# Reading the gather indices from a small copied tile, in two stages of a graph network kernel

## The chip, the cores and the metric

The kernel runs on one core of a Trainium2 chip. The metric is the device time of one execution in microseconds. The core has five engines with instruction streams of their own: PE (TensorE: matmuls and transposes), DVE (VectorE), ACT (ScalarE), POOL (GpSimd) and SP (SyncE, which here only issues DMAs). They work at the same time and keep in step through semaphores.

## The reference, cut to what matters

Two layers of a graph network over N = 12500 nodes with 64 channels and E = 212500 edges, which are sorted by their receiving node `dst`:

```python
h = relu(layernorm(x))
# layer 0: an MLP on each edge, then the maximum over the edges of each receiver
e = concat([h[dst], h[src] - h[dst]])
x = x + segment_max(relu(e @ W1 + b1) @ W2 + b2, dst)
h = relu(layernorm(x))
# layer 1: an MLP with batch norm on each edge, the sum by receiver, an MLP with batch norm on each node
m = concat([h[src], edge_attr]) @ W1a + b1a
m = relu(batchnorm(m)) @ W2a + b2a
out = concat([h, segment_sum(m, dst)]) @ W1b + b1b
x = x + relu(batchnorm(out)) @ W2b + b2b
```

Batch norm needs the statistics over all edges before any edge can go on, so there are passes over the edges with results in HBM between them. `src` is in no order: the row of each sending node has to be gathered, edge by edge.

## The kernel before, in words

The kernel has six stages with a barrier of all engines after each. The edges are padded to 416 blocks of 512 (BLK = 128 partitions x J = 4). Every loop is unrolled when the program is built: `pipeline(engine, steps, unroll, stages)` writes, for each step and each pair (lag, function), the function for the block `step - lag`, so that an engine's list of functions is its order of work. In it r and s are the round and the place in the round, and k = r*U + s is the block. `at_least(engine, semaphore, value)` makes an engine wait; what stands behind on that engine waits too.

- Stage 1 prepares tables for each node, masks, and the transposed sender indices `src_cols` (int32, one column of 128 indices for each block and j). `src_cols` is a piece of the large tile `node_sums`.
- Stage 2 (scope s2) is layer 0 on the edges. A step treats two blocks at once, k of the first and k + 208 of the second half, so there are HB = 208 steps (called blocks below) with U = 4 buffers. POOL gathers 2 x 4 columns of 128 rows from `send_table` into `send_in` (L711). PE transposes the receivers' rows (L738), spreads the mask over the partitions (L741) and transposes the gathered rows (L745). ACT copies the mask out of PSUM (L757). DVE fills each receiver's row over its edges (L794) and adds the gathered row (L802). ACT applies relu (L769), PE multiplies by W2 (L723), DVE takes a running maximum (L785), PE transposes back (L730), ACT copies out (L763), and SP stores (L696). SP also loads the receivers' rows and the masks (L689, L691).
- Stage 3 gathers the maxima at each node's last edge (L851) and does the second layer norm. Its gathers take their indices from a small tile, `node_idx`, which POOL copies from `end_row` (L847).
- Stage 4 (scope s4) is the first half of layer 1 on the edges: NBLK = 416 blocks, U = 8 buffers, H = 4. POOL gathers 4 columns from `norm_table` into the left half of `pairs` (L985), SP loads the edge attributes (L966) and ACT copies them into the right half (L1047). PE transposes (L999), ACT copies out of PSUM (L1041), PE multiplies by W1a (L1006), DVE adds the bias and gathers statistics (L1095, L1098), and SP stores. Every fourth block PE and ACT also take a piece of the node product (L1014 to L1071).
- Stage 5 normalizes and sums by running sum, and stage 6 is the MLP on the nodes.

The waits around the gathers: gather(k) of stage 2 waits until PE has turned block k - 4 (`send_turned`), as it overwrites that buffer; gather(k) of stage 4 waits for `turned` of block k - 8. PE waits for the gathers of a block (`gathered[s]`). ACT's order in a step n of stage 2 is copy_mask(n - 2), rows_out(n - 4), relu(n - 2); in stage 4 it is take_node(n), copy_edge(n - 3), copy(n - 4), copy_node(n - 4), bias_node(n - 8).

Of the kernel before, what the change touches and what calls it, by code (L numbers as in the profile page):

```python
# [20 lines left out]
P = 128  # L21
# [5 lines left out]
I32 = mybir.dt.int32  # L27
# [6 lines left out]
def at_least(eng, semaphore, value):  # L34

    if isinstance(value, int) and value <= 0:
        return
    eng.wait_ge(semaphore, value)


def at_least_apart(eng, semaphore, value, passed):

    at_least(eng, semaphore, value)
    if not isinstance(value, int):
        eng.sem_inc(passed, 1)
# [30 lines left out]
def pipeline(eng, steps, unroll, stages):  # L79

    for step in range(steps + max(lag for lag, _ in stages)):
        for lag, stage in stages:
            if 0 <= step - lag < steps:
                stage((step - lag) // unroll, (step - lag) % unroll)


def gnn_kernel(nc, x, src, dst, edge_attr, W1, b1, W2, b2, W1a, b1a, g1a, be1a, W2a, b2a,
# [5 lines left out]
    J = 4  # L98
# [7 lines left out]
    NBLK = EP // BLK  # L106
    HB = NBLK // 2
# [42 lines left out]
    with stack:  # L150
        def tensor(scope, name, shape, dt=F32):
            return scope.enter_context(nc.sbuf_tensor(name, shape, dt))
# [4 lines left out]
        def sem(name):  # L157
            phase_sems.append(nc.alloc_semaphore(name))
            return phase_sems[-1]
# [27 lines left out]
        src_cols = node_sums[:, src_at:src_at + NBLK * J].bitcast(I32).rearrange("p (k j) -> p k j", j=J)  # L187
# [40 lines left out]
        with ExitStack() as s1:  # L228
# [51 lines left out]
            dst_in, src_in, x_in, w_in, mid_in = (sem(n) for n in ("dst_in", "src_in", "x_in", "w_in", "mid_in"))  # L280
# [367 lines left out]
        with ExitStack() as s2:  # L648
            U = 4
            recv_in = tensor(s2, "recv_in", [P, U, J, 2 * C])  # L650
            mask_in = tensor(s2, "mask_in", [2, U, BLK], BF16)
            send_in = tensor(s2, "send_in", [P, U, J, 2, C])
            mask = tensor(s2, "mask", [P, 2, BLK])
            filled = tensor(s2, "filled", [P, 2, BLK])
            joined = tensor(s2, "joined", [P, 2, BLK])
# [10 lines left out]
            loaded = [sem(f"loaded{i}") for i in range(U)]  # L666
            gathered = [sem(f"gathered{i}") for i in range(U)]
            stored = [sem(f"stored{i}") for i in range(U)]
            (recv_turned, mask_spread, mask_copied, send_turned, fill_done, join_done, hidden_done, msg_done, max_done,
             back_turned, rows_made, w2_clear, w2_in) = (  # L670
                sem(n) for n in ("recv_turned", "mask_spread", "mask_copied", "send_turned", "fill_done", "join_done",
                                     "hidden_done", "msg_done", "max_done", "back_turned", "rows_made", "w2_clear", "w2_in"))
            fill_start = sem("fill_start")
            pool_passed, dve_passed = sem("pool_passed2"), sem("dve_passed2")
# [27 lines left out]
            @block.gpsimd  # L702
            def _(pool):
                nc.gpsimd.memset(w2_twice[:, :], 0.0).then_inc(w2_clear, 1)

                def gather(r, s):
                    k = r * U + s
                    at_least_apart(pool, send_turned, k - U + 1, pool_passed)
                    for t in range(2):
                        for j in range(J):  # L710
                            pool.indirect_dma_start(out=send_in[:, s, j, t, :], out_offset=None, in_=send_table,  # L711
                                                    in_offset=bass.IndirectOffsetOnAxis(ap=src_cols[:, t * HB + k, j:j + 1], axis=0)
                                                    ).then_inc(gathered[s], 16)

                pipeline(pool, HB, U, [(0, gather)])
# [34 lines left out]

            @block.scalar
            def _(act):
                def copy_mask(r, s):
                    k = r * U + s
                    at_least(act, mask_spread, k + 1)
                    at_least(act, max_done, k - 1)
                    nc.scalar.copy(mask[:, s % 2, :], ps_mask[:, :]).then_inc(mask_copied, 1)  # L757

                def rows_out(r, s):
                    k = r * U + s  # L760
                    at_least(act, back_turned, k + 1)
                    at_least(act, stored[s], 16 * r)
                    nc.scalar.copy(max_rows[:, s, :], ps_back[s % 2][:, :, :].rearrange("p j q -> p (j q)")).then_inc(rows_made, 1)  # L763

                def relu(r, s):
                    k = r * U + s
                    at_least(act, join_done, k + 1)
                    at_least(act, msg_done, k - 1)
                    nc.scalar.activation(hidden[:, s % 2, :], joined[:, s % 2, :], ACT.Relu).then_inc(hidden_done, 1)  # L769

                pipeline(act, HB, U, [(2, copy_mask), (4, rows_out), (2, relu)])

            @block.vector
            def _(dve):
# [131 lines left out]
        with ExitStack() as s4:  # L906
            U = 8
            H = U // 2
            edge_in = tensor(s4, "edge_in", [P, U, J, C])
            pairs = tensor(s4, "pairs", [P, U, J, 2 * C])  # L910
            pairs_t = tensor(s4, "pairs_t", [P, 2, BLK])
            hid = tensor(s4, "hid", [P, U // 4, 4, BLK])
            stats = tensor(s4, "stats4", [P, NBLK, 6])
# [19 lines left out]
            loaded = [sem(f"loaded4_{i}") for i in range(U)]  # L933
            gathered = [sem(f"gathered4_{i}") for i in range(U)]
            stored = [sem(f"stored4_{i}") for i in range(U // 4)]
            w_in, turned, copied, multiplied, hid_made, stats_made, root_ready, root_made = (
                sem(n + "4") for n in ("w_in", "turned", "copied", "multiplied", "hid_made", "stats_made", "root_ready", "root_made"))
            edge_copied = sem("edge_copied")
            pool_passed, dve_passed = sem("pool_passed4"), sem("dve_passed4")
            block = s4.enter_context(nc.Block())  # L940
# [38 lines left out]
            @block.gpsimd  # L979
            def _(pool):  # L980
                def gather(r, s):
                    k = r * U + s
                    at_least_apart(pool, turned, k - U + 1, pool_passed)
                    for j in range(J):
                        pool.indirect_dma_start(out=pairs[:, s, j, 0:C], out_offset=None, in_=norm_table,  # L985
                                                in_offset=bass.IndirectOffsetOnAxis(ap=src_cols[:, k, j:j + 1], axis=0)
                                                ).then_inc(gathered[s], 16)

                pipeline(pool, NBLK, U, [(0, gather)])
# [46 lines left out]
            def _(act):  # L1036
# [6 lines left out]
                def copy_edge(r, s):  # L1043
# [2 lines left out]
                    at_least(act, turned, k - U + 1)  # L1046
                    nc.scalar.copy(pairs[:, s, :, C:2 * C], edge_in[:, s, :, :]).then_inc(edge_copied, 1)  # L1047

                def take_node(r, s):
                    if s % NODE_EVERY:  # L1050
                        return
                    i, q = r * (U // NODE_EVERY) + s // NODE_EVERY, s // NODE_EVERY
                    at_least(act, node_turned, i - 1)
                    nc.scalar.copy(node_in[:, q, :], norm_deg[:, bass.ds(i, 1), :].rearrange("p a c -> p (a c)")).then_inc(node_taken, 1)
# [21 lines left out]
                    act.wait_ge(w_multiplied, 2)  # L1076
                    nc.scalar.copy(w_sum[:, :], ps_node_h[:, :]).then_inc(w_ready, 1)

                def take_node_first(r, s):
                    if r == 0 and s == H:  # L1080
                        prepare()
                    take_node(r, s)

                pipeline(act, NBLK, U, [(0, take_node_first), (H - 1, copy_edge), (H, copy), (H, copy_node), (U, bias_node)])
                act.wait_ge(root_ready, 1)
                nc.scalar.activation(sums[:, 3:4], sums[:, 2:3], ACT.Sqrt).then_inc(root_made, 1)

# [328 lines left out]
```

## Time and profile before

| | |
|---|---|
| median of 3 runs | 5918.02 us (5915.79 to 5926.05) |
| profiled execution, its own time | 5918.02 us |
| its span, first to last instruction | 5916.2 us |
| instructions | 34006 |
| busy: PE, DVE, ACT, POOL | 2544.0, 2042.2, 1398.4, 3570.2 us |
| gathers on POOL, stages 2 and 4 | 1664 each, 946 ns each |

A busy time is the sum of the durations of an engine's instructions. The idle time before an instruction is put down to what released it: another engine's instruction, a DMA, "remote" (a semaphore whose sender the profile does not name), or "issue", which is time with nothing waited for that the profile shows. Names of DMAs and tiles in that place can be wrong where a semaphore's number is used again in a later stage. The ends of PE's instructions are modelled, not measured.

### The profile page before, as it was taken

The page shows a single profiled execution, that of the slowest core. Times are in us where ns is not written, and L with a number is a line of the kernel's source. Part 1 is how long each engine was busy: PE and PEld are TensorE (multiplying, and loading weights), DVE is VectorE, ACT ScalarE, POOL GpSimd, SP SyncE. Part 2 cuts the span into 40 slices and gives each one's busy share as a digit, 9 for nine tenths or more (in the row PEclk, how much of TensorE's full clock was granted, in tenths as well). Part 3 has the DMA queues.
Part 4 walks back from the last instruction along what each step waited for, and adds up shares of the span by engine and source line. Part 5 has one row for each costly group of instructions (what it writes and reads, how often), then busy time and mean ns, then how long its engine had stood idle before and what let it go on. Part 6 is the DMA issues. An engine that isn't in the chain of part 4 may idle for free. (4 is left out here: it accounts for less than half of the span.)

```text
span 5916.2 us, 34006 instructions
## 1 busy us (share of the span) xinstructions
PE 2544.0 (43%) x8675; PEld 1514.2 (26%) x8675; DVE 2042.2 (35%) x2739; ACT 1398.4 (24%) x2486; POOL 3570.2 (60%) x3776
## 2 busy tenths in 40 slices
PE   2114444444444444441144444443444444457776
PEld 1012222222222222221022222222222222235555
DVE  5212222222222222224322222222222222269995
ACT  6101111111111111111111111111111111148884
POOL 5666666666666666665566666666666666631112
PEclk9986655666566666665565566566666656668887
DMA  9512222222222222222233333333333333369993
GB/s 356 161 44 66 73 70 68 72 70 70 69 70 74 66 73 71 68 72 50 53 95 91 87 97 87 98 98 87 97 88 98 88 93 93 96 211 420 422 420 130
DMA packets 351133, 696.87 MB, mean 118 GB/s; under 512 B 133445, under 2 KB 190543, under 8 KB 304247
## 3 DMA queue, kind: packets, MB, share of 16 engines
q1 hardware_dynamic: 204908, 558.27, 25.6%
q0 software_dynamic: 119328, 128.91, 10.9%
q10 hardware_dynamic: 26706, 7.50, 0.6%
q8 instruction: 76, 1.25, 0.1%
q14 instruction: 115, 0.94, 0.0%
HBM read 349.70 MB, written 344.74 MB: 117 GB/s over the span
## 5 line engine op out<-in xcount | busy, mean ns | idle before, releaser
L985 POOL DMA_INDIRECT pairs<-norm_table,node_sums x1664 | 1573.8, 946 | 795.7 <-issue 473.4
L711 POOL DMA_INDIRECT send_in<-send_table,node_sums x1664 | 1573.8, 946 | 773.0 <-issue 486.2
L1006 PE MATMUL ps_hid<-pairs_t,w1a 128*128 128x512 f32 x832 | 689.6, 924 | 1146.5 <-issue 667.8
L723 PE MATMUL ps_msg<-hidden,w_twice 128*128 128x512 f32 x416 | 423.0, 1119 | 1338.3 <-issue 919.3
L1095 DVE TENSOR_SCALAR hid<-ps_hid,vec 128x512 f32<-128x512 f32 x416 | 311.7, 749 | 1743.8 <-remote 989.0
L1041 ACT COPY pairs_t<-ps_pairs 128x512 f32<-128x512 f32 x416 | 244.0, 587 | 1640.1 <-DMA recv_edges<-node_sums 1100.7
L794 DVE TENSOR_TENSOR_SCAN filled<-mask,filled,ps_recv 128x512 f32<-128x512 f32 x208 | 266.2, 1280 | 879.9 <-ACT mask L757 712.4
L757 ACT COPY mask<-ps_mask 128x512 f32<-128x512 f32 x208 | 121.9, 586 | 1652.3 <-remote 894.2
L1228 DVE TENSOR_TENSOR_SCAN total<-ps_mask,total,hid 128x1024 f32<-128x1024 f32 x208 | 488.7, 2350 | 49.7 <-PE ps_mask L1178 24.8
L1006 PEld LDWEIGHTS ps_hid<-pairs_t,w1a 128*128 128x128 f32 x832 | 182.8, 273 | 1232.5 <-issue 721.1
L785 DVE TENSOR_TENSOR_SCAN maxima<-mask,maxima,ps_msg 128x512 f32<-128x512 f32 x208 | 266.2, 1280 | 631.7 <-issue 347.3
L723 PEld LDWEIGHTS ps_msg<-hidden,w_twice 128*128 128x128 f32 x416 | 101.2, 302 | 1398.4 <-issue 962.1
L999 PE MATMUL ps_pairs<-ident,pairs 128*128 128x128 f32 x1664 | 367.0, 363 | 198.6 <-ACT pairs L1047 149.4
L999 PEld LDWEIGHTS ps_pairs<-ident,pairs 128*128 128x128 f32 x1664 | 294.1, 193 | 504.0 <-issue 294.0
L1164 POOL DMA_INDIRECT node_sums<-hid_edges,end_idx x100 | 94.6, 946 | 483.1 <-SPq L1149 476.7
L1187 PE MATMUL ps_back<-ident,total 128*128 128x128 f32 x1664 | 287.7, 328 | 143.1 <-DVE total L1228 119.2
L1187 PEld LDWEIGHTS ps_back<-ident,total 128*128 128x128 f32 x1664 | 257.0, 204 | 229.3 <-DVE total L1228 176.8
L1098 DVE BATCH_NORM_STATS2 stats<-hid 128x6 f32<-128x512 f32 x416 | 288.3, 693 | 14.3
L1201 ACT ACTIVATE hid<-hid,shift,gain 128x1024 f32<-128x1024 f32 x208 | 258.0, 1241 | 74.4 <-DMA hid<-hid_edges 74.1
L738 PE MATMUL ps_recv<-ident,recv_in 128*128 128x128 f32 x832 | 207.3, 400 | 144.1 <-DMA mask_in<-same_max 144.1
L769 ACT ACTIVATE hidden<-joined 128x512 f32<-128x512 f32 x208 | 130.9, 629 | 522.2 <-DVE joined L802 272.7
L730 PEld LDWEIGHTS ps_back<-ident,maxima 128*128 128x128 f32 x832 | 183.8, 229 | 231.7 <-issue 230.8
(174 smaller groups left out, 2952.9 us busy)
## 6 DMA issues: line engine op xcount, KB each, us to landing
hid_edges<-hid SPq DMA_DIRECT2D x104, 1024.0 KB
hid<-hid_edges SPq DMA_DIRECT2D x104, 1024.0 KB
hid_edges<-rows SPq DMA_DIRECT2D x104, 1024.0 KB
recv_edges<-node_sums SPq DMA_DIRECT2D x52, 1024.0 KB
recv_in<-recv_edges SPq DMA_DIRECT2D x208, 256.0 KB
max_edges<-max_rows SPq DMA_DIRECT2D x208, 256.0 KB
edge_in<-in_edge_attr_dram SPq DMA_DIRECT2D x415, 128.0 KB
send_in<-send_table,node_sums POOLq DMA_INDIRECT x1664
```

Source lines behind the costliest of these rows:

```text
L711: pool.indirect_dma_start(out=send_in[:, s, j, t, :], out_offset=None, in_=send_table, in_offset=bass.IndirectOffsetOnAxis(ap=src_cols[:, ...
L723: nc.tensor.matmul(ps_msg[:, :], w2_twice[:, :], hidden[:, s % 2, :], start=True, stop=True).then_inc(msg_done, 1)
L785: nc.vector.tensor_tensor_scan(maxima[:, s % 2, :], mask[:, s % 2, :], ps_msg[:, :], maxima[:, 1 - s % 2, BLK - 1:BLK], ALU.min, ALU.max). ...
L794: nc.vector.tensor_tensor_scan(filled[:, s % 2, :], mask[:, s % 2, :], ps_recv[s % 2][:, :], filled[:, 1 - s % 2, BLK - 1:BLK], ALU.min, A ...
L985: pool.indirect_dma_start(out=pairs[:, s, j, 0:C], out_offset=None, in_=norm_table, in_offset=bass.IndirectOffsetOnAxis(ap=src_cols[:, k, ...
L999: mm = nc.tensor.transpose(ps_pairs[s % 2][:, j::J], pairs[:, s, j, :], ident[:, :])
L1006: nc.tensor.matmul(ps_hid[s % 2][:, :], w1a[:, :], pairs_t[:, s % 2, :], start=True, stop=True).then_inc(multiplied, 1)
L1095: nc.vector.tensor_scalar(part, ps_hid[s % 2][:, :], vec[:, 0:1], None, ALU.add).then_inc(hid_made, 1)
L1098: nc.vector.bn_stats(stats[:, bass.ds(k, 1), :].rearrange("p a q -> p (a q)"), part[:, 0:valid]).then_inc(stats_made, 1)
L1187: mm = nc.tensor.transpose(ps_back[h][:, j * P:(j + 1) * P], total[:, s % 2, h * (JS // 2) + j::JS], ident[:, :])
L1201: nc.scalar.activation(part, part, ACT.Relu, bias=shift[:, 0:1], scale=gain[:, 0:1]).then_inc(relu_done, 1)
L1228: nc.vector.tensor_tensor_scan(total[:, s % 2, part], ps_mask[h][:, :], hid[:, s % HR, part], before, ALU.mult, ALU.add).then_inc(sum_done, 1)
```

## The change

In stages 2 and 4 the indices of a few blocks are first copied by ACT into a small tile, and the gathers read their index column from there and no longer from `src_cols`.

- Stage 2: `send_idx` [128, 2, 2, 8]. ACT's new function `copy_idx` stands first in its step; at even s it copies the columns of blocks k and k + 1, for both halves, in one instruction. POOL waits for it (`idx_copied`) ahead of gather(k) with even k, before the wait for `send_turned`.
- Stage 4: `send_idx4` [128, 2, 16]. At s = 0 and 4 ACT copies the columns of four blocks, first in its step; POOL waits for it ahead of gather(k) with k a multiple of 4. `take_node_first` becomes `copy_idx_first`, and take_node stands in the list by itself.

```diff
 # stage 2
+            send_idx = tensor(s2, "send_idx", [P, 2, 2, 2 * J], I32)
...
                 def gather(r, s):
                     k = r * U + s
+                    if s % 2 == 0:
+                        at_least(pool, idx_copied, r * (U // 2) + s // 2 + 1)
                     at_least_apart(pool, send_turned, k - U + 1, pool_passed)
                     for t in range(2):
                         for j in range(J):
+                            col = (s % 2) * J + j
                             pool.indirect_dma_start(out=send_in[:, s, j, t, :], out_offset=None, in_=send_table,
-                                                    in_offset=bass.IndirectOffsetOnAxis(ap=src_cols[:, t * HB + k, j:j + 1], axis=0)
+                                                    in_offset=bass.IndirectOffsetOnAxis(ap=send_idx[:, s // 2, t, col:col + 1], axis=0)
                                                     ).then_inc(gathered[s], 16)
...
+                cols = src_cols[:, :, :].rearrange("p (t k) j -> p t (k j)", t=2)
+                def copy_idx(r, s):
+                    if s % 2 == 0:
+                        nc.scalar.copy(send_idx[:, s // 2, :, :], cols[:, :, bass.ds((r * U + s) * J, 2 * J)]).then_inc(idx_copied, 1)
...
-                pipeline(act, HB, U, [(2, copy_mask), (4, rows_out), (2, relu)])
+                pipeline(act, HB, U, [(0, copy_idx), (2, copy_mask), (4, rows_out), (2, relu)])
 # stage 4
+            send_idx = tensor(s4, "send_idx4", [P, 2, H * J], I32)
...
+                    if s % H == 0:
+                        at_least(pool, idx_copied, r * 2 + s // H + 1)
                     at_least_apart(pool, turned, k - U + 1, pool_passed)
                     for j in range(J):
+                        col = (s % H) * J + j
                         pool.indirect_dma_start(out=pairs[:, s, j, 0:C], out_offset=None, in_=norm_table,
-                                                in_offset=bass.IndirectOffsetOnAxis(ap=src_cols[:, k, j:j + 1], axis=0)
+                                                in_offset=bass.IndirectOffsetOnAxis(ap=send_idx[:, s // H, col:col + 1], axis=0)
                                                 ).then_inc(gathered[s], 16)
...
+                def copy_idx(r, s):
+                    if s % H == 0:
+                        nc.scalar.copy(send_idx[:, s // H, :], cols[:, bass.ds((r * U + s) * J, H * J)]).then_inc(idx_copied, 1)
...
-                def take_node_first(r, s):
-                    if r == 0 and s == H:
+                def copy_idx_first(r, s):
+                    copy_idx(r, s)
+                    if isinstance(r, int) and r == 0 and s == H:
                         prepare()
-                    take_node(r, s)
...
-                pipeline(act, NBLK, U, [(0, take_node_first), (H - 1, copy_edge), (H, copy), (H, copy_node), (U, bias_node)])
+                pipeline(act, NBLK, U, [(0, copy_idx_first), (0, take_node), (H - 1, copy_edge), (H, copy), (H, copy_node), (U, bias_node)])
```

## Rows read from the trace of the kernel before

**Rows 1.** The page: busy us of each engine, and POOL in 40 slices.

```profile
PE 2544.0 (43%) x8675; PEld 1514.2 (26%) x8675; DVE 2042.2 (35%) x2739; ACT 1398.4 (24%) x2486; POOL 3570.2 (60%) x3776
...
POOL 5666666666666666665566666666666666631112
```

**Rows 2.** Busy by stage: us; PE, PEld, DVE, ACT, POOL; PE clock, DMA share, GB/s.

```profile
344.00:2692.00 2348.00, 1000.68 (x3065) 582.41 (x3065) 664.54 (x614) 348.09 (x613) 1573.80 (x1664) 0.63 0.26 69
...
2885.00:5238.00 2353.00, 1000.89 (x2781) 523.32 (x2782) 588.02 (x821) 436.21 (x1133) 1573.80 (x1664) 0.61 0.32 92
```

**Rows 3.** Groups by line, POOL: busy us, mean ns | idle before, releasers.

```profile
L711 POOL DMA_INDIRECT send_in<-send_table,node_sums x1664 | 1573.8, 946 | 773.0 <-issue 486.2 <-remote 286.8
L985 POOL DMA_INDIRECT pairs<-norm_table,node_sums x1664 | 1573.8, 946 | 795.7 <-issue 473.4 <-DMA recv_edges<-node_sums 268.1 <-PE ps_pairs L999 35.8
```

**Rows 4.** Timeline of POOL in stage 2: start, duration, [idle before <-releaser].

```profile
1518.49 0.94 POOL L711 DMA_INDIRECT send_in<-send_table,node_sums  x1 [4.13 <-remote]
1519.74 0.94 POOL L711 DMA_INDIRECT send_in<-send_table,node_sums  x1 [0.30 <-issue]
...
1528.50 0.94 POOL L711 DMA_INDIRECT send_in<-send_table,node_sums  x1 [0.30 <-issue]
...
1552.39 0.94 POOL L711 DMA_INDIRECT send_in<-send_table,node_sums  x1 [4.18 <-remote]
```

**Rows 5.** Timeline of PE in stage 2.

```profile
1507.85 0.39 PE L741 MATMUL ps_mask<-mask_in,sel 2*128 2x512 bf16 x1
1508.17 0.66 PE L745 MATMUL ps_send<-ident,send_in 128*128 128x128 f32 x4
...
1525.13 0.39 PE L741 MATMUL ps_mask<-mask_in,sel 2*128 2x512 bf16 x1
```

**Rows 6.** Timeline of ACT in the same stretch.

```profile
1518.19 0.59 ACT L757 COPY mask<-ps_mask 128x512 f32<-128x512 f32 x1 [14.09 <-remote]
...
1520.96 0.63 ACT L769 ACTIVATE hidden<-joined 128x512 f32<-128x512 f32 x1 [1.70 <-DVE joined L802]
1525.55 0.59 ACT L757 COPY mask<-ps_mask 128x512 f32<-128x512 f32 x1 [3.96 <-PE ps_mask L741]
...
1528.32 0.63 ACT L769 ACTIVATE hidden<-joined 128x512 f32<-128x512 f32 x1 [1.69 <-DVE joined L802]
```

**Rows 7.** Timeline of the start of stage 2 (it starts at 344).

```profile
372.03 0.60 PE L741 MATMUL ps_mask<-mask_in,sel 2*128 2x512 bf16 x1
...
385.18 0.59 ACT L757 COPY mask<-ps_mask 128x512 f32<-128x512 f32 x1 [16.92 <-remote]
...
401.50 0.54 PE L741 MATMUL ps_mask<-mask_in,sel 2*128 2x512 bf16 x1
...
413.33 0.94 POOL L711 DMA_INDIRECT send_in<-send_table,node_sums  x1 [0.30 <-issue]
...
421.58 0.59 ACT L757 COPY mask<-ps_mask 128x512 f32<-128x512 f32 x1 [23.85 <-remote]
...
423.26 0.94 POOL L711 DMA_INDIRECT send_in<-send_table,node_sums  x1 [9.00 <-remote]
```

**Rows 8.** A small ACT copy (groups by line), and gathers of stage 3 (timeline).

```profile
L1054 ACT COPY node_in<-node_sums 128x65 f32<-128x65 f32 x104 | 26.0, 250 | 3.2 <-PEq L167 3.2
...
2723.53 0.97 POOL L851 DMA_INDIRECT max_in<-max_edges,node_idx  x1 [0.48 <-POOL node_idx L847]
2724.81 0.95 POOL L851 DMA_INDIRECT max_in<-max_edges,node_idx  x1 [0.30 <-issue]
```

**Rows 9.** Timeline of POOL and ACT in stage 4.

```profile
3811.26 0.59 ACT L1041 COPY pairs_t<-ps_pairs 128x512 f32<-128x512 f32 x1 [11.57 <-DMA recv_edges<-node_sums]
3811.50 0.95 POOL L985 DMA_INDIRECT pairs<-norm_table,node_sums  x1 [2.74 <-DMA recv_edges<-node_sums]
...
3822.60 0.59 ACT L1041 COPY pairs_t<-ps_pairs 128x512 f32<-128x512 f32 x1 [1.92 <-PE ps_pairs L999]
...
3857.41 0.95 POOL L985 DMA_INDIRECT pairs<-norm_table,node_sums  x1 [3.47 <-DMA recv_edges<-node_sums]
```

More of the change, by code:

```diff
@@ L668, in gnn_kernel @@
             stored = [sem(f"stored{i}") for i in range(U)]
-            (recv_turned, mask_spread, mask_copied, send_turned, fill_done, join_done, hidden_done, msg_done, max_done,
+            (idx_copied, recv_turned, mask_spread, mask_copied, send_turned, fill_done, join_done, hidden_done, msg_done, max_done,
              back_turned, rows_made, w2_clear, w2_in) = (
-                sem(n) for n in ("recv_turned", "mask_spread", "mask_copied", "send_turned", "fill_done", "join_done",
+                sem(n) for n in ("idx_copied", "recv_turned", "mask_spread", "mask_copied", "send_turned", "fill_done", "join_done",
                                      "hidden_done", "msg_done", "max_done", "back_turned", "rows_made", "w2_clear", "w2_in"))
@@ L935, in gnn_kernel @@
             stored = [sem(f"stored4_{i}") for i in range(U // 4)]
-            w_in, turned, copied, multiplied, hid_made, stats_made, root_ready, root_made = (
-                sem(n + "4") for n in ("w_in", "turned", "copied", "multiplied", "hid_made", "stats_made", "root_ready", "root_made"))
+            idx_copied, w_in, turned, copied, multiplied, hid_made, stats_made, root_ready, root_made = (
+                sem(n + "4") for n in ("idx_copied", "w_in", "turned", "copied", "multiplied", "hid_made", "stats_made", "root_ready", "root_made"))
             edge_copied = sem("edge_copied")
@@ L1047, in copy_edge @@
                     nc.scalar.copy(pairs[:, s, :, C:2 * C], edge_in[:, s, :, :]).then_inc(edge_copied, 1)
+                cols = src_cols[:, :, :].rearrange("p k j -> p (k j)")
+                def copy_idx(r, s):
+                    if s % H == 0:
+                        nc.scalar.copy(send_idx[:, s // H, :], cols[:, bass.ds((r * U + s) * J, H * J)]).then_inc(idx_copied, 1)
                 def take_node(r, s):
```

## The prediction, made before the changed kernel was run

> **What bounds the kernel now.** I read the page's busy line and the POOL slices first. POOL is the busiest engine, 60%, and stands at 6 tenths through two long stages [rows 1]. The busy times by stage give their size: 2348 us with 1664 gathers (stage 2), and 2353 us with 1664 more (stage 4), together 4701 of 5916 us [rows 2]. In both, POOL is busy 1573.8 us and no other engine is busy more than half the stretch. So the two stages hang on POOL in some way, and the groups of POOL instructions say how: a gather takes 946 ns, and before the 1664 of each stage POOL is idle 773.0 and 795.7 us. Some 480 us of that are "issue" and belong to the gather; the rest, 286.8 and about 322 us, are waits [rows 3].
>
> The timeline shows both parts. Inside a run of gathers one starts every 1.25 us (1518.49, 1519.74). Then POOL stands 4.13 us, and the next stand ends at 1552.39: 33.9 us for 24 gathers, which are 3 blocks of 8 [rows 4]. 24 x 1.25 = 30.0, so the stand costs 3.9 us in three blocks, or 1.28 us a block; 208 blocks x (10.0 + 1.28) = 2346 us, the stage. In stage 4 a block has 4 gathers, 5.0 us, and 2353 / 416 = 5.66 us a block: 0.66 us of standing each.
>
> What does POOL wait for? For PE's turn of the block four back (eight in stage 4). Here the rows need care. PE's mask product and gather turns are drawn at 1507.85 and 1508.17 [rows 5], but ACT's mask copy, which waits for that product, starts at 1518.19 after 14.09 us of idleness, and POOL starts at 1518.49 [rows 4, 6]. One block later mask product and copy lie 0.42 us apart (1525.13, 1525.55) [rows 5, 6]. So every third block PE's word that it is done arrives some 10 us late. The stage's start shows what goes with it. POOL gathers without a break until 414.3; the mask copies start at 385.18 and 421.58 (the product of the second is drawn at 401.50), so a block takes 36 us; POOL then stands 9.00 us, and with that things move again [rows 7]. I read: while POOL issues gathers without a break, PE's completions get through slowly after a while; when POOL has stood about 3.9 us they come all at once, and the consumers run free at 7.4 us a block (mask copies at 1518.19 and 1525.55) until they are stuck again. The three-block rhythm is that: POOL's buffers let it run on until it must stop, and the stop frees PE.
>
> **The change, part by part.**
> 1. The gathers read their index column from a small tile. The nearest row is stage 3, whose gathers read one already: 0.95 us each, 1.25 us apart [rows 8], as in stages 2 and 4. Cost 0; had the small tile been faster, stage 3 would show it.
> 2. ACT gets 104 + 104 copies of 16 columns. Nearest rows: a 65-column ACT copy at 250 ns [rows 8]; 208 x 0.25 = 52 us of ACT. ACT is busy 348 of 2348 and 436 of 2353 us [rows 2], and each copy stands just after a relu (stage 2) or a pairs copy (stage 4), where ACT next waits for PE: 4 us at 1521.6 to 1525.55 [rows 6]. Hidden; without that cover 52 us.
> 3. POOL gets a second wait at every second head of a block in stage 2 and every fourth in stage 4, 208 in all. A head with one wait shows the usual 0.30 us (1528.50, eight gathers after 1518.49) [rows 4]; the head after an index copy in stage 3 shows 0.48 against 0.30 [rows 8]. So 0 to 0.18 us each, 0 to 37 us. I take 10, since many of them lie inside a stand that is there anyway.
> 4. What the new wait waits for is the real change. ACT works in order. In stage 2 the copy for blocks k and k+1 stands behind relu(k-3); until now gather(k) needed only turn(k-4). All gathers of later blocks queue behind that wait on POOL. In the rows: POOL began the fourth block after the one that PE announced at 1518.19 at 1518.49. With the change it needs the relu of the next block, 1528.32 + 0.63, plus 0.25 of copy: 1529.2, or 10.7 us later [rows 4, 6]. So the lead of POOL shrinks by more than a block, and its stands come at even blocks only and end later.
>
> How long is a stand then? From POOL's stop to the announcement 3.9 us; from mask copy to end of relu 1518.19 to 1521.59, 3.4 us; copy and wait 0.4: 7.7 us if the stuck block is k-3. If k-4 is stuck, one more free block, 7.4 us, 15.1 in all. How often? Now 1.28 us of standing per block suffice to get PE's announcements through. A stand of 7.7 us should so last for 7.7 / 1.28 = 6 blocks: 67.7 / 6 = 11.28, no change. But it can only fall on even blocks, and the stand is partly spent waiting for ACT and DVE with nothing left to announce; with one every 4 blocks it is 47.7 / 4 = 11.92 us a block, +0.64, 133 us over the stage. I take two thirds of the blocks at 11.92 and a third at 11.28: +89 us. Bounds: below, 10.0 us a block, POOL never stopped, -266; above, 4 blocks with 15.1 us, 13.8 us a block, +520.
>
> Stage 4: the copy for blocks k to k+3 stands behind the pairs copy of k-5; now turn(k-8) is needed. POOL stops at multiples of 4. At present it stands 2.74 to 3.47 us at a time [rows 9], 0.66 us a block. After 12 blocks that would be 7.9 us: enough for the announcement and one or two pairs copies, of which free-running ACT makes one in some 3.8 us (3811.26 to 3822.60, three blocks) [rows 9]. 12 blocks: (60 + 7.9) / 12 = 5.66. I take 0 here; bounds: 8 blocks with a stand of 3.5, 5.44, -92 us; 12 with 3.5 + 11.3, 6.23, +237 us.
>
> Sum: 89 + 0 + 10 = +99 us on the profiled execution's 5918.02 us (span 5916.2, 1.8 around it), which is also the median of the runs: 6017 us.
>
> By the Trainium skill's rule that the engine of highest occupancy is the most contended one ("Perfetto Trace Analysis", Identifying the Most-Contended Engine) POOL alone would count, and the sum would be parts 1 and 3 only, 0 to +37 us; that is rival D, with its chance.
>
> **Rivals.**
> A. *Conserved standing.* What POOL must stand depends only on how many announcements PE has to make, 1.28 and 0.66 us a block, however it is cut up; the change adds no PE instruction. For it: stage 2 stands 267 us for 3065 PE matmuls and stage 4 273 us for 2781 [rows 2], nearly the same for each although the buffers are 4 and 8 blocks deep. Against: the later release wastes part of a stand. Time 5918 to 5955 us, 5936 at its middle. The Trainium skill ("NOTIFIC — the notification-queue block", Overflow: three behaviours) says that the block that takes an engine's records holds the engine back rather than lose one inside; such a cause would count records and so fit this rival. No row shows such a queue.
> B. *The shorter lead helps (faster).* The new wait stops POOL earlier, before PE is badly behind, so that the announcements never get stuck for 10 us. Place: the heads of even blocks in stage 2; price: down to 10.0 us a block, 5652 us in full, 5785 at half. It decides where the relu of k-1 is done before POOL ends its pair, 20 us after the restart: free-running it would be, at 14.8 us (2 x 7.4). Against: the stage's start, where POOL has no lead at all and the mask product drawn at 372.03, 28 us after the start, is heard of at 385.18 all the same [rows 7].
> C. *Every pair waits for two blocks.* The stuck block is mostly k-4: 13.8 us a block, 6438 us. For it: at the stage's start two mask copies in a row came late [rows 7]; against: after a stand the next block runs free [rows 6], so k-3 is usually the stuck one.
> D. *Nothing happens*: the copies are always early, POOL's stands are as before; the same time as A. The rows speak against it: at 1518.49 the copy would be 10.7 us late.
>
> **How the numbers follow.** Forecast 0.45; A and D together 0.22; B 0.23; C 0.10. What a measurement here can tell from no change is 0.2%, 12 us. A and D give half "same", half slower; the forecast and C are slower; B is faster. Faster 0.23, same 0.11, slower 0.66. Range: from B at a third of its price (5918 - 89 = 5829, say 5835) to the forecast with 11.92 everywhere and part of stage 4's upper bound (5918 + 133 + 10 + 95 = 6156, say 6155). The likeliest case alone: 5960 to 6110.
>
> **What would show it.** In the profile after: stage 2 with POOL's long stands 16 or 32 gathers apart rather than 24, of 7 to 10 us, released by the ACT copy; its length near 2440 us; gathers still 946 ns, 1.25 us apart (part 1); block heads at 0.30 to 0.48 (part 3); stage 4's stands at multiples of 16 gathers, its length near 2353 us; stages 1, 3, 5 and 6 unchanged. Wrong would be: stage 2 shorter than 2340 us (B), stands totalling as before (A), or stands of 15 us at every fourth block (C). The weakest step is how often PE gets stuck under another rhythm, because I have no cause for it, only its price in one rhythm.

## The result, and the profile after

| | before | after |
|---|---|---|
| median of the runs | 5919.36 us (5915.79 to 5926.05, 4 runs) | 6163.65 us (6151.90 to 6184.61, 4 runs) |
| ratio | | 1.0416 (1.0385 to 1.0445) |
| profiled execution: its time, its span | 5918.02, 5916.2 us | 6172.69, 6170.9 us |

The changed kernel is 4.2% slower, 244 us where 99 were forecast, and the time lies 9 us above the upper end of the range. The span grew by 254.7 us. By the first and last gather of each stage, stage 2 grew from 2346.3 to 2553.0 us (+206.7) and stage 4 from 2351.1 to 2411.5 us (+60.4). The stretch between them is 14.8 us shorter, and the rest moved by +2.4 us. That stretch is no part of the change: it is 195.2 us in the profile before, 180.4 after, and between 173 and 206 us in those of the experiments, none of which edits it.

The windows of the two stages, after (columns as in [rows 2]):

```profile
341.50:2895.00 2553.50, 1014.87 (x3095) 588.88 (x3095) 668.84 (x618) 359.46 (x718) 1574.01 (x1664) 0.61 0.24 64
3074.50:5487.00 2412.50, 922.61 (x2780) 481.51 (x2780) 581.84 (x821) 449.99 (x1235) 1573.79 (x1664) 0.63 0.31 90
```

POOL does the same work in the same busy time, 1574 us for 1664 gathers, and the granted clock of PE is within 0.02 of before. All of the loss is standing: time in which POOL is idle before a gather because it waits. Below, a *stand* is such an idle time of over 2 us, and PE's *word* is the semaphore increment with which PE says that a piece of work is done. The groups by line say what POOL stood for, and what the new copies cost:

```profile
L715 POOL DMA_INDIRECT send_in<-send_table,send_idx x1664 | 1574.0, 946 | 979.5 <-issue 492.9 <-ACT send_idx L762 485.3 <-remote 0.9
L1000 POOL DMA_INDIRECT pairs<-norm_table,send_idx x1664 | 1573.8, 946 | 856.2 <-issue 488.7 <-ACT send_idx L1069 364.5 <-DMA recv_edges<-node_sums 1.5
...
L1069 ACT COPY send_idx<-node_sums 128x16 int32<-128x16 int32 x104 | 21.6, 208 | 3.2 <-PEq L167 3.2
L762 ACT COPY send_idx<-node_sums 128x16 int32<-128x16 int32 x104 | 19.4, 188 | 158.7 <-PEq L167 158.7
```

A gather still takes 946 ns. Beside [rows 3], "issue" grew by 6.7 and 15.3 us. That is mostly bookkeeping: with fewer stands, 17 and 53 more of the usual gaps of 0.305 us are counted as "issue", 5.2 and 16.2 us. The waits of stage 2 (remote 286.8) have turned into ACT send_idx 485.3, those of stage 4 (about 322) into ACT send_idx 364.5. The 364.5 hold the first wait of stage 4, 18.5 us, which is as long before and is part of its 322.

One cycle of stage 2, the timeline of POOL after:

```profile
1484.55 0.94 POOL L715 DMA_INDIRECT send_in<-send_table,send_idx  x1 [0.30 <-issue]
1494.22 0.94 POOL L715 DMA_INDIRECT send_in<-send_table,send_idx  x1 [8.73 <-ACT send_idx L762]
...
1547.25 0.94 POOL L715 DMA_INDIRECT send_in<-send_table,send_idx  x1 [13.29 <-ACT send_idx L762]
```

And ACT's mask copy (L768), relu (L780) and index copy (L762) after, in the same stretch:

```profile
1490.46 0.59 ACT L768 COPY mask<-ps_mask 128x512 f32<-128x512 f32 x1 [12.00 <-remote]
...
1493.23 0.63 ACT L780 ACTIVATE hidden<-joined 128x512 f32<-128x512 f32 x1 [1.69 <-DVE joined L813]
1493.76 0.19 ACT L762 COPY send_idx<-node_sums 128x16 int32<-128x16 int32 x1
...
1530.73 0.59 ACT L768 COPY mask<-ps_mask 128x512 f32<-128x512 f32 x1 [20.97 <-remote]
...
1538.46 0.63 ACT L780 ACTIVATE hidden<-joined 128x512 f32<-128x512 f32 x1 [6.66 <-DVE joined L813]
1543.49 0.59 ACT L768 COPY mask<-ps_mask 128x512 f32<-128x512 f32 x1 [4.41 <-PE ps_mask L745]
...
1546.26 0.63 ACT L780 ACTIVATE hidden<-joined 128x512 f32<-128x512 f32 x1 [1.69 <-DVE joined L813]
1546.79 0.19 ACT L762 COPY send_idx<-node_sums 128x16 int32<-128x16 int32 x1
```

POOL stops at 1485.49. The mask copy of k-3 comes 4.97 us later, its relu ends at 1493.86, the index copy at 1493.95, and POOL starts 0.27 us after that: 8.73 us. Before, the word needed was the turn itself; the mask copy of k-4 came 3.8 us after the stop and POOL started 0.3 us later [rows 4, 6]. The second stand is the other kind. The mask copy of k-4 had come late, after 20.97 us, but still before the stop. POOL stops at about 1533.96; ACT waits 6.66 us for the joined rows of k-4, whose relu ends at 1539.09; only then comes all of block k-3 (mask copy 1543.49, relu, index copy), and POOL has stood 13.29 us. Counted over the stage there are 51 stands, every one at a fourth block: 42 of the first kind, mean 8.74 us, and 9 of the second, mean 13.08. Before there were 69, one every three blocks in most cases, mean 4.1.

In stage 4 there were 77 stands of 3.5 us on average, 40 of them seven blocks after the last. After there are 52, all at multiples of four blocks and 40 of them after eight: 46 of mean 5.97 us and 6 of mean 11.9. ACT's timeline shows what is in them. Of the 89 idle times over 1 us before, 86 hold one pairs copy, that of k-8, and then POOL goes on. Of the 52 stands after, 20 hold one pairs copy (k-5; mean 5.0 us), 20 hold two (6.4 us) and 12 hold three (9.9 us). Two neighbours, 45.88 us or eight blocks apart, in the timeline of POOL in stage 4 after:

```profile
4003.34 0.94 POOL L1000 DMA_INDIRECT pairs<-norm_table,send_idx  x1 [6.30 <-ACT send_idx L1069]
...
4049.22 0.95 POOL L1000 DMA_INDIRECT pairs<-norm_table,send_idx  x1 [6.09 <-ACT send_idx L1069]
```

### The profile page after: what moved, and what is told of

Read it like the earlier page. It is cut to its first block and busy times, and to the rows that moved or that the text cites. A ratio compares the mean times of both kernels' runs of the same rounds, so it can differ in the third digit from the quotient of the medians.

```text
span 6170.9 us, 34418 instructions
## 1 busy us (share of the span) xinstructions
PE 2478.8 (40%) x8675; PEld 1481.8 (24%) x8675; DVE 2036.0 (33%) x2739; ACT 1424.0 (23%) x2694; POOL 3574.8 (58%) x3776
## 3 DMA queue, kind: packets, MB, share of 16 engines
q8 instruction: 76, 1.25, 0.1%
## 5 line engine op out<-in xcount | busy, mean ns | idle before, releaser
L715 POOL DMA_INDIRECT send_in<-send_table,send_idx x1664 | 1574.0, 946 | 979.5 <-issue 492.9
L1000 POOL DMA_INDIRECT pairs<-norm_table,send_idx x1664 | 1573.8, 946 | 856.2 <-issue 488.7
L1021 PE MATMUL ps_hid<-pairs_t,w1a 128*128 128x512 f32 x832 | 623.4, 841 | 1004.6 <-issue 737.1
L1014 PE MATMUL ps_pairs<-ident,pairs 128*128 128x128 f32 x1664 | 352.1, 351 | 481.3 <-issue 261.4
L768 ACT COPY mask<-ps_mask 128x512 f32<-128x512 f32 x208 | 121.9, 586 | 1478.3 <-remote 902.1
L1014 PEld LDWEIGHTS ps_pairs<-ident,pairs 128*128 128x128 f32 x1664 | 270.3, 185 | 782.3 <-issue 518.7
L1021 PEld LDWEIGHTS ps_hid<-pairs_t,w1a 128*128 128x128 f32 x832 | 168.9, 253 | 1068.6 <-issue 803.3
L780 ACT ACTIVATE hidden<-joined 128x512 f32<-128x512 f32 x208 | 130.8, 629 | 726.2 <-DVE joined L813 384.4
L813 DVE TENSOR_TENSOR joined<-filled,ps_send 128x512 f32<-128x512 f32 x208 | 143.1, 688 | 390.9 <-remote 332.4
```

The source lines that it names most:

```text
L1014: mm = nc.tensor.transpose(ps_pairs[s % 2][:, j::J], pairs[:, s, j, :], ident[:, :])
L1021: nc.tensor.matmul(ps_hid[s % 2][:, :], w1a[:, :], pairs_t[:, s % 2, :], start=True, stop=True).then_inc(multiplied, 1)
```

## The experiments

Each group of experiments had its own chip, and the length of the stands differs between the groups (the change in stage 2 costs 207 us in the profiles above, and 281 us more than the untouched stage in the first group). So each group is compared within itself. All ratios are to the kernel before, run beside it on the same chip. The lengths of the stages and the stands come from one profiled execution each.

### Which part carries the loss

The first group splits the change. `e1` keeps it in stage 2 only, `e2` in stage 4 only. `e3` keeps copies and waits, but the gathers read the old index columns:

```diff
-   in_offset=bass.IndirectOffsetOnAxis(ap=send_idx[:, s // 2, t, col:col + 1], axis=0)
+   in_offset=bass.IndirectOffsetOnAxis(ap=src_cols[:, t * HB + k, j:j + 1], axis=0)
```

`e4` keeps everything but copies two pieces further ahead, into a ring of four, in both stages:

```diff
-   if s % 2 == 0:
-       nc.scalar.copy(send_idx[:, s // 2, :, :], ...)
+   if k % 2 == 0:
+       for p in ([0, 1, 2] if k == 0 else [k // 2 + 2]):
+           nc.scalar.copy(send_idx[:, p % 4, :, :], cols[:, :, bass.ds(p * 2 * J, 2 * J)]).then_inc(idx_copied, 1)
```

> The change made in stage 2 alone. Theory 1 (late release: POOL waits at even blocks for an ACT copy that stands behind the relu of block k-3): all that stage 2 lost stays, 207 us of the 246, so 6126 us, with POOL standing about 9.3 us at every 32nd gather. Theory 2 (the cost sits in the copies, the second wait and the read from the small tile, the same number of gathers in both stages): half of it, about 6040 us.

> The change made in stage 4 alone. Theory 1: the 60 us that stage 4 lost, 5980 us, stage 2 with its stands every 24 gathers as before. Theory 2: about 6040 us.

> Copies and waits as in the changed kernel, but the gathers read src_cols as before. Theory 1: no difference to the changed kernel, 6150 to 6180 us. Theory 2 as far as it is the small tile that costs: back towards 5920 us.

> The same copies, waits and small tiles, but a ring of four pieces that ACT fills two pieces (4 blocks in stage 2, 8 in stage 4) ahead of use, so that the new wait is always met. Theory 1: 5920 us, at most 37 more for the second wait, stands every 24 gathers again, released by PE. Theory 2: 6164 us, as nothing but the place of the copies changed.

| before 5955.26 us | median | ratio | stage 2 | stage 4 |
|---|---|---|---|---|
| e1, stage 2 only | 6208.48 | 1.0435 (1.0396 to 1.0474) | 2642.2 | 2364.2 |
| e2, stage 4 only | 6038.22 | 1.0138 (1.0121 to 1.0155) | 2360.9 | 2453.5 |
| e3, waits kept, old columns | 6281.12 | 1.0527 (1.0491 to 1.0562) | 2641.8 | 2458.9 |
| e4, copied ahead | 5990.78 | 1.0054 (1.0037 to 1.0071) | 2398.7 | 2371.7 |

Each stage loses by itself: 281 us in stage 2 (e1 against e2) and 89 us in stage 4. Both are more than the 207 and 60 us that were expected from the first profile. The small tile is innocent, since without it (e3) both stages are as long. And when the copies are early (e4), nine tenths of e3's loss are gone (35.5 us are left of 325.9) and POOL waits for PE's turn again. The groups by line of POOL in e4:

```profile
L715 POOL DMA_INDIRECT send_in<-send_table,send_idx x1664 | 1573.9, 946 | 825.3 <-issue 504.3 <-remote 319.6 <-PE ps_send L749 0.9
L1003 POOL DMA_INDIRECT pairs<-norm_table,send_idx x1664 | 1573.8, 946 | 816.8 <-issue 484.8 <-DMA recv_edges<-node_sums 287.6 <-PE ps_pairs L1017 25.4
```

"ACT send_idx" is no longer a releaser of any weight. Of the 38 us that stage 2 still loses against e2, 20.7 are "issue" (504.3 against 483.6 in e2). They are not the price of the second waits: where POOL doesn't stand, the gap at a head with two waits is 0.305 us (56 of them), the same as inside a block. Nearly all of the 20.7 us lies in 14 gaps of 0.9 to 1.9 us, before the second gather of blocks that lie twelve apart; in e2 those gaps are 0.45 us at most. No run shows what they are. The stands did not return to every 24 gathers, as was expected, but neither are they there in e2's untouched stage 2, where most come after two or three blocks.

### Is it the relu chain in the stand?

If what is lost is the way from mask copy to relu inside the stand, a copy put ahead of the relu must win most of it back. `e9` (stage 2 alone changed) makes the copy directly behind the mask copy of k-3, into a ring of four pieces; `e10` leaves it behind the relu of k-3, but copies and waits for every block and not for pairs; `e12` is the kernel before with nothing but the wait:

```diff
 # e9
-   pipeline(act, HB, U, [(0, copy_idx), (2, copy_mask), (4, rows_out), (2, relu)])
+   pipeline(act, HB, U, [(2, copy_mask), (2, lambda r, s: copy_idx(r, s) if r + s else None), (4, rows_out), (2, relu)])
 # e10
-   if s % 2 == 0:
-       at_least(pool, idx_copied, r * (U // 2) + s // 2 + 1)
+   at_least(pool, idx_copied, k + 1)
 # e12, against the kernel before
+   if s % 2 == 0:
+       at_least(pool, hidden_done, k - 2)
```

> The change in stage 2 alone, but each index copy stands right behind ACT's mask copy of block k-3 (with a ring of four pieces) and no longer behind its relu, so POOL is released some 3.4 us earlier in each stand. Theory 1 with stands at every fourth block: the stand falls from 8.7 to 5.3 us, 51 times 3.4 = 173 us less than the change in stage 2 alone, that is 30 to 80 us above the kernel before. Rival (PE needs those long stands, they are not waste): the time of the change in stage 2 alone, over 200 us above.

> The change in stage 2 alone with a copy and a wait for every block instead of every second one, still behind the relu of k-3. If a stand is as long as before and only comes as soon as PE's word is late: stands at every third block, (30 + 8.7) / 3 = 12.9 us a block, 340 us above the kernel before. If it is the pairing that makes POOL stop too seldom and then too long: less than the change in stage 2 alone, under 200 us above.

> The kernel before, where POOL in stage 2 waits at even blocks for ACT's relu of block k-3, and nothing is copied or read elsewhere. Theory 1: all of what the change in stage 2 alone costs, about 200 to 250 us. Any share of the copies or the small tile would be missing here.

| before 5921.86 us | median | ratio | stage 2 | stands |
|---|---|---|---|---|
| e9, copy before relu | 6293.16 | 1.0626 (1.0608 to 1.0643) | 2734.3 | 51, every 4th block, mean 13.2 |
| e10, each block | 5955.16 | 1.0053 (1.0036 to 1.0070) | 2395.4 | most after 3 blocks, mean 4.8 |
| e12, the wait alone | 6228.87 | 1.0519 (1.0495 to 1.0544) | 2659.1 | 51, every 4th block, mean 11.6 |

The wait alone, with no copy and no small tile, brings the loss: 307 us, more than the 200 to 250 expected. e9 was expected at 30 to 80 us above the kernel before and lost 371. Together the other two overturned what I held at that time. An earlier release (e9) made it worse, and the same late release looked at before every block (e10) costs a tenth of it. What costs is that POOL looks only at every second block. The late release by itself, asked for at every block, costs 33 us.

ACT in one stand of e9 (POOL stops at 1304.25 and starts at 1318.18) shows what is in it: the announcements of two blocks, one after the other, 7.8 us apart, before the index copy at 1317.71.

```profile
1309.42 0.58 ACT L770 COPY mask<-ps_mask 128x512 f32<-128x512 f32 x1 [20.35 <-remote]
...
1317.23 0.59 ACT L770 COPY mask<-ps_mask 128x512 f32<-128x512 f32 x1 [4.41 <-PE ps_mask L745]
1317.71 0.21 ACT L764 COPY send_idx<-node_sums 128x16 int32<-128x16 int32 x1
```

In 49 of e9's 51 stands both lie inside. Why an earlier release leaves nearly every stand with two announcements, no run shows.

### Pairs without ACT, and pauses

That left three questions: whether pairs cost without any wait for ACT (`e13`), whether the unbroken run of gathers is what delays the word (`e14`: e12's wait and a POOL fill of 1.36 us at each head), and whether stage 4's loss is only its shorter lead (`e15`: both stages wait at every block for the turn that the changed kernel's grouped heads need at the latest, k-3 and k-5).

```diff
 # e13
-   at_least_apart(pool, send_turned, k - U + 1, pool_passed)
+   if s % 2 == 0:
+       at_least_apart(pool, send_turned, k - U + 2, pool_passed)
 # e14
+   at_least(pool, cleared2, k)
+   if s % 2 == 0:
+       at_least(pool, hidden_done, k - 2)
+   nc.gpsimd.memset(idle_row[:, :], 0.0).then_inc(cleared2, 1)
 # e15, stage 2 and stage 4
+   at_least_apart(pool, send_turned, k - U + 2, pool_passed)
+   at_least_apart(pool, turned, k - U + 4, pool_passed)
```

> Before, but in stage 2 POOL waits only at even blocks, there for the turn of block k-3 (which covers k+1 too); no wait for ACT. Theory 'grouping' (releasing POOL only every two blocks is what costs, whatever engine gives the word): stands only at even blocks, every fourth block, of 6 us and more, stage 2 over 2400 us, time 5980 to 6200 us. Rival 'ACT's chain' (the way from mask copy to relu inside the stand is what costs): without it the stand is back at 4 to 5 us, stage 2 below 2370 us, time 5915 to 5940 us.

> Before, but in stage 2 with the wait alone at even blocks (relu of k-3) and, besides, a POOL fill of 1.3 us at each head of a block. Theory 'unbroken run' (the wait costs because POOL then issues 32 gathers without a break, after which PE's backlog takes longer to come through): the pauses keep PE's word from sticking, the wait is always met in time, heads of 1.5 us without longer stands, time within 0.5% of before, 5900 to 5950 us. Rival 'late release' (the relu of k-3 is late in any rhythm, being the work of a block that comes after the turn): stands at every second or fourth block stay, on top of the pauses, time 6150 us or more.

> Before, but POOL waits at every block for the turn of k-3 in stage 2 and of k-5 in stage 4 (the leads that the changed kernel has at its grouped heads), without ACT and without grouping. Theory 'grouping': both stages as long as before within 10 us, time 5905 to 5930 us. Rival 'shorter lead costs in stage 4': stage 4 longer by up to the 60 us measured for the change, time 5950 to 5980 us.

| before 5921.25 us | median | ratio | stage 2 | stage 4 |
|---|---|---|---|---|
| e13, turns in pairs | 6122.35 | 1.0349 (1.0332 to 1.0366) | 2557.9 | 2349.6 |
| e14, wait and pauses | 5958.64 | 1.0069 (1.0053 to 1.0086) | 2396.2 | 2352.3 |
| e15, shorter lead, no groups | 5909.84 | 0.9984 (0.9974 to 0.9993) | 2348.4 | 2353.3 |

e13 is the kernel before with one wait changed and no ACT in it, and it loses 201 us, all in stage 2. `e5` (below) asks for the same turn, k-3, at every block and loses nothing (0.9986, against the kernel before on its own chip), so what is left between the two is the grouping alone. Most of its waits in stage 2 are for PE's turn, 401.7 us in 37; another 96.1 us in 35 are "remote" (POOL; us in total, times, longest):

```profile
POOL send_in L712 <- PE ps_send L746: 401.7, 37, 13.5
```

Its stands are of two kinds. ACT in one of the long ones (POOL stops at 1192.98 and starts at 1205.21, 12.23 us later):

```profile
1196.83 0.58 ACT L758 COPY mask<-ps_mask 128x512 f32<-128x512 f32 x1 [22.48 <-remote]
...
1204.38 0.58 ACT L758 COPY mask<-ps_mask 128x512 f32<-128x512 f32 x1 [4.15 <-PE ps_mask L742]
```

The first copy, 3.85 us after the stop, is that of k-4, as in the kernel before [rows 4, 6]. There it would have released POOL. Here POOL needs k-3, which PE could not begin while k-4 was stuck: another 7.55 us. Of the 51 stands in which a mask copy falls, 25 hold two (mean 12.4 us) and 26 hold one (mean 5.7). After runs of only two blocks e13 stands 3.0 us, 11.33 us a block, as cheap as before; after four, 10.9 us, 12.7 a block (with idle times of 1 to 2 us counted as stands too, 11.53 and 12.95 a block).

e14 takes e12's wait as it is and brings the loss from 307 to 37 us. The group of the fills, which now stand first behind that wait:

```profile
L713 POOL MEMSET idle_row<- 128x1490 f32 x208 | 282.2, 1357 | 65.4 <-ACT hidden L775 63.8 <-issue 1.5
```

Where POOL pauses 1.36 us before each block, the relu of k-3 is in time at all but 13 waits. So the place of that relu in the order is not enough to make it late; it is late where the word from PE is held up in an unbroken run. e15 shows that a lead of three and of five blocks is enough in both stages. In stage 4 of e15, 83 of 87 idle times over 1 us hold one pairs copy (k-5), mean 3.3 us, where the changed kernel's stands hold up to three. What remains of the change in stage 4 is its grouping by four blocks, and that its word comes through ACT's copy; no run parts these two, but two or three pairs copies in a stand point to the grouping: asked at every block, POOL never lacks more than one word. e15 is also, with e5 (below), one of two that are faster than the kernel before, by 0.16%.

### What the stands are made of

Four runs changed the kernel before in stage 2 only, to find what sets the 1.28 us of standing per block: `e5` with a lead of three blocks, `e6` with the mask product issued five times, `e7` with six more semaphore increments by PE in each block, `e8` with a POOL fill of 1.36 us at each head, and `e11`, run beside e9, e10 and e12, with gathers of 128 bytes a row for 256.

```diff
 # e5
+   at_least_apart(pool, send_turned, k - U + 2, pool_passed)
 # e6
+   for again in range(5):
+       mm = nc.tensor.matmul(ps_mask[:, :], sel2[:, :], mask_in[:, s, :], start=True, stop=True)
 # e7, after the transposes of L730 and L745
+   if j < J - 1:
+       mm.then_inc(extra, 1)
 # e8
+   at_least(pool, cleared2, k)
+   nc.gpsimd.memset(idle_row[:, :], 0.0).then_inc(cleared2, 1)
 # e11
+   pool.indirect_dma_start(out=send_in[:, s, j, t, 0:C // 2], out_offset=None, in_=half_rows, ...)
```

> The kernel before, but POOL in stage 2 must wait for the turn of block k-3 instead of k-4, so that its lead is a block shorter and PE itself still releases it at every block. If the shorter lead is what costs: most of what stage 2 lost, +200 us. If it is that the release comes behind ACT's relu and only at even blocks (theory 1): within 40 us of the kernel before.

> The kernel before with the mask product of stage 2 written five times instead of once: four more matmuls with their weight loads per block, some 1.5 us of PE, which is busy 43% of the stage. If the time at which PE's completions get through depends on how many instructions PE has run: POOL's standing in stage 2 grows by about a fourth to a half, +60 to +130 us. If PE's own time does not matter: no change.

> The kernel before with six more semaphore increments per block from PE's transposes of stage 2, and no instruction more. If it is the number of signals from PE that is limited: five signals a block become eleven, POOL's standing at least doubles, +200 us or more. If it is the number of instructions: no change.

> The kernel before with a memset of about 1.3 us on POOL at the head of each of the 208 blocks of stage 2. If PE gets through whenever POOL issues no gather, these pauses take the place of the stands: POOL waits for PE hardly at all and the time is that of the kernel before within 40 us. If only a stand of some length frees PE, the pauses come on top: +270 us.

> The kernel before with gathers of stage 2 that fetch half a row, 128 bytes instead of 256 for each of the 128 indices; the other half of send_in is cleared once, so the output is not the reference's. If what holds up PE's completions is the number of bytes the gathers move: the stands of stage 2 go, down to 2080 us for the stage, some 260 us less in all. If it is the number of gathers or of their packets: no change.

| | median | ratio | stage 2 |
|---|---|---|---|
| e5 (before 5922.01) | 5912.33 | 0.9986 (0.9976 to 0.9995) | 2347.2 |
| e6 | 5944.52 | 1.0040 (1.0025 to 1.0054) | 2362.4 |
| e7 | 5938.01 | 1.0026 (1.0017 to 1.0036) | 2363.8 |
| e8 | 5920.52 | 0.9999 (0.9989 to 1.0008) | 2351.6 |
| e11 (before 5921.86) | 5925.70 | 1.0004 (0.9995 to 1.0014) | 2348.7 |

Four more PE instructions a block add 22.5 us to the time and six more signals 16.0 us; neither is what had been expected if PE's instructions (60 to 130 us) or its signals (over 200 us) set the pace. Half the bytes take nothing away, and a shorter lead costs nothing. e8 is the telling one. POOL's groups by line:

```profile
L715 POOL DMA_INDIRECT send_in<-send_table,node_sums x1664 | 1571.5, 944 | 499.8 <-issue 474.7 <-remote 25.1
...
L711 POOL MEMSET idle_row<- 128x1490 f32 x208 | 282.6, 1359 | 0.1
```

282.6 us of work were put into POOL, the waits fell from 286.8 to 25.1 us, and the time did not move. In every variant without grouping POOL leaves off gathering for 1.3 to 1.5 us a block, by a wait or by other work.

## Why the prediction missed

The profiled sum was 89 + 0 + 10; measured are 206.7 + 60.4 for the stages, with their second waits, and -12.4 for the rest.

1. *Small tile, cost 0*: right. 946 ns after, and e3 shows it by itself.
2. *ACT's copies hidden*: right. They took 188 and 208 ns (250 was the estimate), 41 us in all, behind a relu or a pairs copy.
3. *Second wait, 10 us*: too much, it cost nothing that can be seen. At heads with two waits where POOL doesn't stand the gap is 0.305 us in stage 2 (52 of them) and 0.311 us in stage 4 (51), the usual one. The 22 us by which "issue" grew are 70 more such gaps counted under that name.
4. *The release comes late, the stands fall on even blocks and end with ACT's copy*: right, the mechanism that was forecast, and e4 and e12 show it from both sides. The item names two things at once, the relu ahead of the release and the even blocks, and the runs weigh them: the late release asked for at every block costs 33 us (e10), the even blocks without it 201 us (e13).
5. *How long and how often, stage 2, +89*: the step that failed. Three terms of it. (a) "A stand of 7.7 us should so last for 6 blocks", taken for a third of the blocks: no such rhythm occurred, POOL stood at every fourth block. 69 blocks x 0.64 = 44 us. (b) The word came 5.0 us after the stop and not 3.9, which makes 8.74 for 7.7: 51 x 1.04 = 53 us. (c) The stuck block was k-4 in 9 of 51 stands, which was rival C's case, at 13.08 us (15.1 forecast): 9 x 4.34 = 39 us. A fourth term goes the other way: a stand takes the place of the head's 0.3 us, which I had not taken off, 51 x 0.3 = 15 us. 44 + 53 + 39 - 15 = 121, beside the 118 us missed.
6. *Stage 4, 0*: wrong, +60 (bounds -92 to +237). The same error: "after 12 blocks that would be 7.9 us" supposed that standing can be saved up. That was 35 stands of 7.9 us, 274 us; there came 52, most after 8 blocks, 346 us in all.

Behind 5 and 6 is one reading. I took standing for a currency: so many us bring so many announcements, whenever they are spent. That holds while POOL can stop at the block at which PE's word is missing. Then it stands 4.1 us every three blocks, or 3.0 every two (e13), or 1.36 before each (e8), and 11.3 us a block comes out every time. With the grouped wait POOL passes an even head whose word came in time, issues 16 more gathers whatever happens, and stops a block too late. By then it asks for work that PE has not been able to start, and the stand holds two blocks' chains, one after the other (e9, half of e13's stands at the fourth block, nine in the changed kernel, and two or three pairs copies in 32 of its 52 stands of stage 4). The other 42 stands of the changed kernel in stage 2 hold one chain, and are long by the later word and the relu; that they too come of the grouping is argued from e10 and e13, not seen in them.

The rivals: A's price fits every ungrouped variant but not the change. Of the Trainium skill's statement that was set beside A, in "NOTIFIC — the notification-queue block" (Overflow: three behaviours), e6 and e7 can only say this much: four more instructions a block cost 22.5 us, so if something is counted, PE's instructions weigh little in it. B was refuted by the result, and e5 and e15 give its true size: the shorter lead by itself gives 0.14 to 0.16%. C's case was 9 of 51 stands in the changed kernel; in the experiments, with the wait at even blocks, stands over 10 us were 32 of 51 (e1) and 36 of 51 (e12). Its price was 15.1 us, and e9, which comes nearest to it, measured 13.2. D was refuted by the 485.3 us of waits for the index copy, and with it the 0 to +37 us that the prediction drew from the Trainium skill's rule of the highest occupancy, in "Perfetto Trace Analysis" (Identifying the Most-Contended Engine): POOL was the busiest engine before and after, with the same busy time, and the kernel lost 244 us in its idle time.

What stays open: why PE's word is held up while POOL gathers. The runs show its price and its conditions, not its place. Stage 4, with half as many gathers to a block and other work around them, comes to the same 1.41 us a gather as stage 2, so the pace may be one of the gathers themselves; whether PE's late word is its cause or its sign, no run tells apart. Why it comes 3.9 us after a stop in one rhythm and 5.0 in another isn't settled either. Whether a wait at each block for an earlier copy in stage 4 would take back its 60 us was not tried by itself; e15 has that lead, but no copies.

## What to carry to other kernels

A wait that is asked once for two blocks is not the same wait at half the price: here the engine ran on through the block at which it should have stopped, and then needed the word for work that could not yet begin. If several blocks must be released together, put the release so far ahead that it is never the last to come (e4: 0.5% where e3 lost 5.3%), or ask for it at every block (e10, e15). And before taking idle time as something that can be moved about, look at where the engine is able to stop.

## What the runs showed of the hardware

- Gathers start every 1.25 us in an unbroken run, but over a whole stage of 1664 none of the kernels went below 2346 us, 1.41 us a gather: with leads of 3, 4, 5 or 8 blocks, with 128 or 256 bytes a row, and with 282.6 us of POOL fills among them.
- In an unbroken run of gathers PE's completions are heard of late, 10 us in a usual cycle of before [rows 5, 6] and 20 us at its start [rows 7]; in after, e9 and e13 ACT stood 20.97, 20.35 and 22.48 us before such a mask copy. With a pause of 1.36 us every 8 gathers POOL's own waits for them fall from 286.8 to 25.1 us (e8).
- Where both are met, two waits ahead of a gather leave the same gap of 0.305 us as none (after, e4).
- The same code of stage 2 differs between the groups, each of which had its own chip: long stands (over 10 us) were 9 of 51 in the changed kernel and 32 of 51 in e1.
